# Causal attention scores on the whole TensorE array with the mask inside the operands, in place of half-array pairs with mask matmuls

## The chip, the cores and the metric

One NeuronCore of a Trainium2 chip runs the kernel. The metric is the time of one execution on the device in microseconds (us). Before the change three runs took 488.06, 492.08 and 492.96 us; the median is 492.08.

## The reference

Eight sequences of 512 tokens with 128 features pass through four residual layers. The third is the one whose scores change here.

```python
x = x + retention(layernorm(x))   # k*v scaled, cumulated over tokens, gated by sigmoid(r)
x = x + ffn(layernorm(x))         # sigmoid(r) * (relu(k)**2 @ Wv), r and k from token mixes
x = x + attention(layernorm(x))   # below
x = x + ffn(layernorm(x))         # same weights as the second

# attention, 16 heads of 8 features
scores = einsum('bhqd,bhkd->bhqk', q, k) / sqrt(8)
scores = scores - slope[h] * abs(pos_q - pos_k)      # ALiBi
scores = where(pos_q >= pos_k, scores, -inf)         # causal
out = softmax(scores) @ v ; out = out @ Wo + bo
```

## The kernel before

Each of the 8 batch elements is one unit of the pipeline. Its 16 heads are four groups of four heads (`G = 4`, `NG = 4`), so there are 32 groups. The time of a group is 12 steps. All engines walk the same steps (`ITERATIONS`, `slots`), and numbers in tables (`PE_STEP`, `DVE_STEP`, `ACT_STEP`, `POOL_STEP`, `SP_STEP`, `SLOT_STEP`, `DELAY_STEP`) say at which step an engine issues what; semaphores hold the data dependences. TensorE issues the scores of two steps at once (`scores(k)`, `scores(k + 1)` at even k), and then what else falls due: products with v, turned tiles, the linear stages of the other layers, which belong to other batch elements.

Scores are computed twice. The **first pass** (`first_pass`, L1247 ff.) makes scores with queries on partitions in the three banks `s1_bank`; VectorE reduces them to row maxima (`block_maxima`, L1004, L1006, L1010). The maxima of a group are turned (`turn_maxima`, L1278), split in two bf16 rows (`m_rows`, L1026 and L1028) and brought by DMA (`m_rows_in`, L551) into two rows of the operand `q_aug`. The **second pass** (`second_pass`, L1281 ff.) makes the scores with keys on partitions, the maximum already subtracted, in the two banks `s2_bank`; ScalarE takes the exponential (L786) to `pt`. Then `weigh_values` (L1319) multiplies with v, four heads side by side in 128x32 pieces of the array. A bank of 512 columns holds one unit: a query tile against all earlier keys, or two or four smaller pieces. There are ten units per pass and group (`P1_UNITS`, `P2_UNITS`).

An operand of the scores has 60 or 62 rows: 48 with the products of three bf16 parts of q and k, 12 for the ALiBi bias, and in the second pass 2 for the maximum. Heads 0 and 1 of a group lie on partitions 0 to 61, heads 2 and 3 on 64 to 125 (`half_of`), so that a matmul uses half the array's rows. The code takes units of both passes in turn, from different halves. The causal mask is a matmul of its own per unit, with 64 rows (`mask_first_pass` L1272, `mask_second_pass` L1303), over the one or two diagonal blocks of the bank, accumulated on the scores.

The bf16 parts go to DRAM (`parts_to_dram`, L561) and from there to the operand rows (`parts_to_rows`, L573): per group two DMAs for q and two for k. All these are issued by SyncE, one after another. `keep_busy` (L1159) issues matmuls without use where TensorE waits at the start and the end.

## Time and profile before

| | |
|---|---|
| median of 3 runs | 492.08 us |
| profiled execution | 495.21 us, span 493.4 us |
| TensorE matmul / weight load busy | 443.3 us (90%) / 235.8 us (48%) |
| VectorE, ScalarE, GpSimd busy | 363.4 (74%), 269.0 (55%), 202.0 (41%) |
| score matmuls, both passes | 1024, and 640 for the mask |
| exponentials | 320 of 128x512, 597 ns each |
| block maxima | 320 reductions of 128x512, 0.68 us each |
| DMA | 40657 packets, 32.33 MB, 66 GB/s over the span |

The chain that ended last goes through the last feed-forward layer of the last batch element and says nothing about the stretch in which the groups run; for that the busy times by stretch, the list of waits and the timeline of TensorE are read.

### The profile page before, as it was taken

To read this page: it belongs to the slowest core of one execution; us is meant where nothing else is said; L and a number is where in the kernel's file an instruction comes from. 1 tells how busy PE (TensorE), PEld (TensorE's weight loads), DVE (VectorE), ACT (ScalarE), POOL (GpSimd) and SP (SyncE) were. 2 spreads that over 40 slices of the span, in tenths; PEclk is the share of its full clock that TensorE was granted. 3 is DMA by queue.
4 is the path that set the end of the run, shared out by engine and by line. 5 is a ranking of instruction groups with operands and counts; after the bars stand their busy time and mean duration, and the time that the engine had idled before them with its cause. 6 is when DMAs were issued, how large, how long until landed. Compare 5 with 4: busy or idle time off the path is not lost. (4 is left out here: it accounts for less than half of the span.)

```text
span 493.4 us, 10273 instructions
## 1 busy us (share of the span) xinstructions
PE 443.3 (90%) x3800; PEld 235.8 (48%) x3800; DVE 363.4 (74%) x877; ACT 269.0 (55%) x494; POOL 202.0 (41%) x312
## 2 busy tenths in 40 slices
PE   8768679879999999999999998899999999989884
PEld 7537443434354545454545444444545444434353
DVE  7636448769689968997799779885999769775123
ACT  3220404456675767477656765567466855755521
POOL 3132565222638173817472656275444404003020
PEclk9989979779999999899989999999899999998897
DMA  8100363410134014410431042104220350000000
GB/s 175 34 22 1 86 187 92 140 34 23 27 104 130 24 33 119 117 37 24 130 111 42 25 128 92 40 23 120 62 81 24 106 153 3 3 24 2 1 23 21
DMA packets 40657, 32.33 MB, mean 66 GB/s; under 512 B 6968, under 2 KB 40120, under 8 KB 40504
## 3 DMA queue, kind: packets, MB, share of 16 engines
q1 hardware_dynamic: 39888, 31.15, 23.0%
q10 hardware_dynamic: 720, 0.53, 0.5%
q8 instruction: 30, 0.49, 0.4%
q14 instruction: 19, 0.16, 0.1%
HBM read 16.72 MB, written 14.68 MB: 64 GB/s over the span
## 5 line engine op out<-in xcount | busy, mean ns | idle before, releaser
L786 ACT ACTIVATE pt<-s_bank 128x512 f32<-128x512 f32 x320 | 176.1, 597 | 105.8 <-PE s_bank L1303 103.2
L1297 PE MATMUL s_bank<-q_aug,k_aug 62*128 62x384 bf16 (+3 forms) x512 | 109.2, 308 | 13.7 <-DMA q_aug<-m_rows 7.7
L1266 PE MATMUL s_bank<-k_aug,q_aug 60*128 60x384 bf16 (+3 forms) x512 | 107.5, 308 | 5.0 <-DMA k_aug<-k_dram 2.9
L1010 DVE TENSOR_REDUCE bmax<-s_bank 128x4 f32<-128x512 f32 x128 | 81.1, 682 | 27.9 <-PE s_bank L1272 27.5
L1319 PE MATMUL o_bank<-pt,v_aug 128*32 128x512 f32 (+3 forms) x1024 | 94.4, 466 | 0.2 <-ACT pt L786 0.2
L1004 DVE TENSOR_REDUCE negm<-s_bank 128x1 f32<-128x512 f32 x128 | 82.0, 680 | 12.0 <-PE s_bank L1272 12.0
L1303 PE MATMUL s_bank<-mq_b,mk_b 64*128 64x256 bf16 (+1 forms) x320 | 75.2, 256 | 0.0
L1272 PE MATMUL s_bank<-mk_b,mq_b 64*128 64x256 bf16 (+1 forms) x320 | 72.6, 256 | 0.0
L1266 PEld LDWEIGHTS s_bank<-k_aug,q_aug 60*128 60x128 bf16 x512 | 34.8, 95 | 73.2 <-issue 21.9
L1297 PEld LDWEIGHTS s_bank<-q_aug,k_aug 62*128 62x128 bf16 x512 | 34.4, 95 | 47.5 <-ACT pt L786 28.9
L1006 DVE TENSOR_REDUCE negm<-s_bank 128x2 f32<-128x512 f32 x64 | 40.9, 679 | 15.9 <-PE s_bank L1272 15.9
L1319 PEld LDWEIGHTS o_bank<-pt,v_aug 128*32 128x32 f32 x1024 | 22.8, 111 | 24.6 <-issue 16.1
L472 POOL TENSOR_TENSOR x<-dx_ffn,x 128x512 f32<-128x512 f32 x7 | 8.9, 1278 | 58.7 <-DVE dx_ffn L979 58.7
L641 POOL TENSOR_TENSOR rrms<-msq,neg_half 128x4 f32<-128x4 f32 x8 | 8.1, 1008 | 60.3 <-DVE msq L949 60.3
L1303 PEld LDWEIGHTS s_bank<-mq_b,mk_b 64*128 64x128 bf16 x320 | 28.8, 97 | 7.2 <-issue 1.2
L1272 PEld LDWEIGHTS s_bank<-mk_b,mq_b 64*128 64x128 bf16 x320 | 27.9, 96 | 0.5
L1159 PE MATMUL o_bank<-ones_f 128*128 128x128 f32 x194 | 26.0, 296 | 1.1 <-POOL ones_f L614 1.1
L1159 PEld LDWEIGHTS o_bank<-ones_f 128*128 128x128 f32 x194 | 25.3, 212 | 2.0 <-POOL ones_f L614 1.1
L444 POOL TENSOR_SCALAR xn_ffn<-x,nmean_ffn,rstd_ffn 128x128 f32<-128x128 f32 x56 | 24.3, 447 | 1.5
L472 POOL TENSOR_TENSOR dx_ffn<-dx_ffn,x 128x512 f32<-128x512 f32 x7 | 8.9, 1267 | 32.8 <-DVE dx_ffn L979 32.8
L628 POOL TENSOR_SCALAR ve_ffn<-mv_ffn 128x4 f32<-128x4 f32 x16 | 3.1, 193 | 45.5 <-DVE mv_ffn L861 44.4
L1163 PE MATMUL a_bank<-xnt_retention,wa 128*128 128x512 f32 x38 | 20.7, 628 | 0.6 <-DVE wa L914 0.3
(182 smaller groups left out, 726.2 us busy)
## 6 DMA issues: line engine op xcount, KB each, us to landing
q_dram<-qparts SPq DMA_DIRECT2D x48, 128.0 KB, 2.4
k_dram<-kparts SPq DMA_DIRECT2D x48, 128.0 KB, 2.4
q_aug<-q_dram SPq DMA_DIRECT2D x64, 96.0 KB, 2.4
k_aug<-k_dram SPq DMA_DIRECT2D x64, 96.0 KB, 2.5
x_in<-x SPq DMA_DIRECT2D x8, 256.0 KB, 3.0
q_aug<-m_rows SPq DMA_DIRECT2D x128, 2.0 KB
out<-dx_ffn SPq DMA_DIRECT2D x7, 256.0 KB, 2.3
k_aug<-aug_k SPq DMA_DIRECT2D x4, 112.0 KB
```

What stands on the lines that cost most here:

```text
L444: last = eng.tensor_scalar(xn[k][:, t, :], SRC[k][b % 2][:, t, :], nmean[k][:, t:t + 1], rstd[k][:, t:t + 1], ALU.add, ALU.mult)
L786: act.activation(pt[s % 2][:, a:a + T], s2_bank[i % 2][:], ACT.Exp).then_inc(exp_done, 1)
L1004: dve.tensor_reduce(negm[nxt][:, h, 3:4], bank[:], AX.X, ALU.max, negate=True).then_inc(s1_free, 1)
L1006: dve.tensor_reduce(negm[nxt][:, h:h + 2, 1:2].rearrange("p h o -> p (h o)"), bank[:].rearrange("p (h k) -> p h k", h=2), AX.X, ALU.max, n ...
L1010: dve.tensor_reduce(bmax[nxt][:, h].rearrange("p a c -> p (a c)")[:, 2:], bank[:].rearrange("p (j k) -> p j k", j=NT), AX.X, ALU.max).then ...
L1159: pe.matmul(bank[:, 0:P], ones_f[:], ones_f[:], start=True, stop=True)
L1163: pe.matmul(bank[:], weight, src, start=True, stop=True).then_inc(signal, 1)
L1266: pe.matmul(s1_of(b, g, i)[:, col:col + cols], q_aug[p][row:row + NKEY, slot, q * P:(q + 1) * P], k_aug[p][row:row + NKEY, slot, 0:cols], ...
L1272: pe.matmul(diagonals(s1_of(b, g, i), P1_DIAGONALS[q]), mq_b[half_of(h):half_of(h) + HALF, :], mask_blocks(mk_b, h, P1_DIAGONALS[q]), star ...
L1297: pe.matmul(s2_bank[i % 2][:, col:col + WIDTH[j]], k_aug[p][row:row + KROWS, slot, j * P:(j + 1) * P], q_aug[p][row:row + KROWS, slot, j * ...
L1303: pe.matmul(diagonals(s2_bank[i % 2], P2_DIAGONALS[j]), mk_b[half_of(h):half_of(h) + HALF, :], mask_blocks(mq_b, h, P2_DIAGONALS[j]), star ...
L1319: last = pe.matmul(o_bank[VW * h:VW * (h + 1), j * P:T], v_aug[p][:, j, head_of(g, h), :], pt[s % 2][:, a:a + w], start=(n == 0 and g % 2 ...
```

## The change

Each head gets its own slot and all 128 partitions of the operand (`q_aug`, `k_aug` are [128, 16, 512] in place of [128, 8, 512]). The rows are now: 48 with the bf16 parts, 2 for the maximum, 12 for the bias, 3 single mask rows (`SINGLES`) and 62 mask rows for pairs of places (`PAIRS`). A block below the diagonal uses the first 65 rows (`OFF_ROWS`), a block on the diagonal all 127 (`ROWS`), and the mask matmuls are gone. A unit is a diagonal matmul of 128 columns and, where there is one, an off-diagonal matmul of the rest, each with its own weight load. First pass and second pass now stand one after the other within a step. The rows for the maximum are zero in the first pass; they come from two zero rows in DRAM with the parts of q. The mask rows are written once for each of the two buffers by broadcast DMAs. The rows of maxima need two DMAs per group (four before), the operand rows two (four before). Of the tables, "weigh values 1" goes from 19 to 18, "operand rows 2" from 24 to 28, "operand rows 3" from 19 to 22, "load" from 38 to 32, "parts q" from 5 to 9, "parts k" from 14 to 11, and about thirty steps and delays of the linear stages move by one to fifteen steps; the fillers of `KEEP_BUSY` change too.

```diff
-            def first_pass(b, g, i, n):
+            def first_pass(b, g, i):
...
-                h, q = P1_UNITS[i][n]
-                col, cols = sum(P * (before + 1) for _, before in P1_UNITS[i][:n]), P * (q + 1)
-                row, slot = half_of(h), slot_of(ng, h)
-                pe.matmul(s1_of(b, g, i)[:, col:col + cols], q_aug[p][row:row + NKEY, slot, q * P:(q + 1) * P],
-                          k_aug[p][row:row + NKEY, slot, 0:cols], start=(n == 0), stop=False)
-
-            def mask_first_pass(b, g, i):
-
-                h, q = P1_UNITS[i][0]
-                pe.matmul(diagonals(s1_of(b, g, i), P1_DIAGONALS[q]), mq_b[half_of(h):half_of(h) + HALF, :],
-                          mask_blocks(mk_b, h, P1_DIAGONALS[q]), start=False, stop=True).then_inc(s1_full, 1)
+                reach(pe, s1_free, b, s1_at(b, g, i) - 2, NG * N1)
+
+                bank, col = s1_of(b, g, i), 0
+                for h, q in P1_UNITS[i]:
+                    slot, queries = slot_of(ng, h), slice(q * P, (q + 1) * P)
+                    if q:
+                        pe.matmul(bank[:, col:col + q * P], q_aug[p][0:OFF_ROWS, slot, queries],
+                                  k_aug[p][0:OFF_ROWS, slot, 0:q * P], start=True, stop=True)
+                    col += q * P
+                    last = pe.matmul(bank[:, col:col + P], q_aug[p][0:ROWS, slot, queries],
+                                     k_aug[p][0:ROWS, slot, queries], start=True, stop=True)
+                    col += P
+                last.then_inc(s1_full, 1)
...
+                bank, col = s2_bank[i % 2], 0
+                for h, j in P2_UNITS[i]:
+                    slot, keys, w = slot_of(g, h), slice(j * P, (j + 1) * P), WIDTH[j] - P
+                    last = pe.matmul(bank[:, col:col + P], k_aug[p][0:ROWS, slot, keys],
+                                     q_aug[p][0:ROWS, slot, keys], start=True, stop=True)
+                    col += P
+                    if w:
+                        last = pe.matmul(bank[:, col:col + w], k_aug[p][0:OFF_ROWS, slot, keys],
+                                         q_aug[p][0:OFF_ROWS, slot, (j + 1) * P:T], start=True, stop=True)
+                    col += w
+                last.then_inc(s2_full, 1)
...
-                    for u in range(2):
-                        row = HALF * u + NKEY + r
-                        sp.dma_start(dst[row:row + 1, 2 * g:2 * g + 2, :].rearrange("o h (i q) -> o (h i) q", q=P),
-                                     m_rows[p][r][2 * NT * u:2 * NT * (u + 1)]).then_inc(m_loaded[p], 16)
+                    sp.dma_start(dst[MROW + r:MROW + r + 1, G * g:G * (g + 1), :].rearrange("o h (i q) -> o (h i) q", q=P),
+                                 m_rows[p][r][:]).then_inc(m_loaded[p], 16)
...
+                for aug, mask in ((q_aug, mask_q), (k_aug, mask_k)):
+                    sp.dma_start(aug[p][SINGLE:ROWS],
+                                 mask.rearrange("r (o t) -> r o t", o=1).to_broadcast([ROWS - SINGLE, H, T]))\
+                      .then_inc(aug_in[p], 16)
...
-    "weigh values 1": 19,
+    "weigh values 1": 18,
```

TensorE, two steps with two units of each pass, between a linear stage of the attention layer and the turning of its output. In the program before, units of the passes stand in turn, each closed by a mask (L1266 first pass, L1297 second pass, L1272 and L1303 their masks):

```order
L1168 MATMUL c_bank<-wb,xnt_attention 128x128 x4
L1266 MATMUL s_bank<-k_aug,q_aug 128x512
L1297 MATMUL s_bank<-q_aug,k_aug 128x512
L1272 MATMUL s_bank<-mk_b,mq_b 128x128
L1303 MATMUL s_bank<-mq_b,mk_b 128x128
L1266 MATMUL s_bank<-k_aug,q_aug 128x512
L1297 MATMUL s_bank<-q_aug,k_aug 128x512
L1272 MATMUL s_bank<-mk_b,mq_b 128x128
L1303 MATMUL s_bank<-mq_b,mk_b 128x128
L1327 MATMUL o_bank<-id_f,o_sb 128x128 x4
```

The same place in the changed program (L1254 and L1257 are the first pass off and on the diagonal, L1280 and L1284 the second pass on and off it):

```order
L1168 MATMUL c_bank<-wb,xnt_attention 128x128 x4
L1254 MATMUL s_bank<-k_aug,q_aug 128x384
L1257 MATMUL s_bank<-k_aug,q_aug 128x128
L1280 MATMUL s_bank<-q_aug,k_aug 128x128
L1284 MATMUL s_bank<-q_aug,k_aug 128x384
L1254 MATMUL s_bank<-k_aug,q_aug 128x384
L1257 MATMUL s_bank<-k_aug,q_aug 128x128
L1280 MATMUL s_bank<-q_aug,k_aug 128x128
L1284 MATMUL s_bank<-q_aug,k_aug 128x384
L1310 MATMUL o_bank<-id_f,o_sb 128x128 x4
```

There are as many matmuls in this place, over 2048 columns in place of 2560, and one pass no longer alternates with the other matmul by matmul.

TensorE, where the units of 256 columns end and the products with v of key tile 1 (L1319, then L1302) follow. Before:

```order
L1303 MATMUL s_bank<-mq_b,mk_b 128x2x128
L1168 MATMUL a_bank<-wa,kvw 128x128 x4
L1319 MATMUL o_bank<-pt,v_aug 32x384 x4
L1266 MATMUL s_bank<-k_aug,q_aug 128x128
L1266 MATMUL s_bank<-k_aug,q_aug 128x384
```

And now:

```order
L1284 MATMUL s_bank<-q_aug,k_aug 128x128
L1302 MATMUL o_bank<-pt,v_aug 32x384 x4
L1168 MATMUL a_bank<-wa,kvw 128x128 x4
L1257 MATMUL s_bank<-k_aug,q_aug 128x128
L1254 MATMUL s_bank<-k_aug,q_aug 128x256
```

The products with v have changed places with the linear stage of the retention layer.

SyncE's DMA queue in one batch element, from the rows of maxima of group 1 to those of group 2 (L551), with the operand rows between them. Before:

```order
L551 DMA q_aug<-m_rows_0 1x8x128 x2
L551 DMA q_aug<-m_rows_1 1x8x128 x2
L573 DMA q_aug<-q_dram 48x2x512 x2
L573 DMA k_aug<-k_dram 48x2x512 x2
L573 DMA q_aug<-q_dram 48x2x512 x2
L573 DMA k_aug<-k_dram 48x2x512 x2
L573 DMA q_aug<-q_dram 48x2x512 x2
L573 DMA k_aug<-k_dram 48x2x512 x2
L573 DMA q_aug<-q_dram 48x2x512 x2
L573 DMA k_aug<-k_dram 48x2x512 x2
L551 DMA q_aug<-m_rows_0 1x8x128 x2
L551 DMA q_aug<-m_rows_1 1x8x128 x2
```

And now:

```order
L551 DMA q_aug<-m_rows_0 1x16x128
L551 DMA q_aug<-m_rows_1 1x16x128
L574 DMA q_aug<-q_dram 50x4x512
L574 DMA k_aug<-k_dram 48x4x512
L574 DMA q_aug<-q_dram 50x4x512
L574 DMA k_aug<-k_dram 48x4x512
L574 DMA q_aug<-q_dram 50x4x512
L574 DMA k_aug<-k_dram 48x4x512
L551 DMA q_aug<-m_rows_0 1x16x128
L551 DMA q_aug<-m_rows_1 1x16x128
L574 DMA q_aug<-q_dram 50x4x512
L574 DMA k_aug<-k_dram 48x4x512
```

Each pair of DMAs on two halves is one, and the operand rows of group 2 stand behind the maxima of group 2.

## Rows read from the trace of the kernel before

**Rows 1.** Busy us (and count) by engine, granted clock, DMA share, GB/s in one stretch

```profile
288.50:340.40 51.90, 48.27 (x447) 24.54 (x447) 42.91 (x104) 32.66 (x63) 27.07 (x42) 1.00 0.24 67
```

**Rows 2.** Waits of TensorE over the execution: total us, times, longest

```profile
PE s_bank L1297 <- DMA q_aug<-m_rows: 7.7, 9, 2.5
PE s_bank L1297 <- ACT pt L786: 5.0, 19, 0.7
```

**Rows 3.** Timeline of TensorE: start, us, engine, line, operation, names, shapes, count

```profile
317.92 0.39 PE L1266 MATMUL s_bank<-k_aug,q_aug 60*128 60x512 bf16 x1
317.92 0.39 PE L1297 MATMUL s_bank<-q_aug,k_aug 62*128 62x512 bf16 x1
...
318.57 0.66 PE L1327 MATMUL o_bank<-id_f,o_sb 128*128 128x128 f32 x4
...
320.55 0.39 PE L1266 MATMUL s_bank<-k_aug,q_aug 60*128 60x512 bf16 x1
...
321.25 1.12 PE L1163 MATMUL c_bank<-xk_ffn,wf 128*128 128x512 f32 x2
322.31 0.40 PE L1297 MATMUL s_bank<-q_aug,k_aug 62*128 62x384 bf16 x4
...
322.75 0.28 PE L1278 MATMUL s_bank<-id_f,negm 128*16 128x128 f32 x1
```

**Rows 4.** Timeline of TensorE, a stretch with units of 256 columns and what follows

```profile
323.96 0.28 PE L1266 MATMUL s_bank<-k_aug,q_aug 60*128 60x256 bf16 x1
...
324.72 1.16 PE L1168 MATMUL c_bank<-wf,k_relu_ffn 128*128 128x128 f32 x8
```

**Rows 5.** Timeline of TensorE, whole-array stages that follow one another

```profile
290.86 0.66 PE L1327 MATMUL o_bank<-id_f,o_sb 128*128 128x128 f32 x4
291.36 1.02 PE L1163 MATMUL a_bank<-xnt_retention,wa 128*128 128x512 f32 x2
...
340.15 1.12 PE L1163 MATMUL a_bank<-xnt_retention,wa 128*128 128x512 f32 x2
341.12 1.05 PE L1168 MATMUL c_bank<-wb,xnt_attention 128*128 128x128 f32 x8
```

**Rows 6.** Timeline of TensorE, matmuls one by one around 256 us

```profile
256.11 0.22 PE L1297 MATMUL s_bank<-q_aug,k_aug 62*128 62x128 bf16 x1
...
256.17 0.27 PE L1303 MATMUL s_bank<-mq_b,mk_b 64*128 64x256 bf16 x1
...
256.28 0.38 PE L1266 MATMUL s_bank<-k_aug,q_aug 60*128 60x512 bf16 x1
...
256.65 0.27 PE L1303 MATMUL s_bank<-mq_b,mk_b 64*128 64x256 bf16 x1
...
256.86 0.33 PE L1153 MATMUL a_bank<-id_f,xn_ffn 128*128 128x128 f32 x1
```

**Rows 7.** Timeline of TensorE, first matmul of a long stretch, and what follows it

```profile
419.32 0.23 PE L1266 MATMUL s_bank<-k_aug,q_aug 60*128 60x128 bf16 x1
...
423.81 0.28 PE L1278 MATMUL s_bank<-id_f,negm 128*16 128x128 f32 x1
```

**Rows 8.** Timeline of ScalarE in the same stretch

```profile
419.92 4.59 ACT L786 ACTIVATE pt<-s_bank 128x512 f32<-128x512 f32 x8
```

**Rows 9.** Timeline of SyncE's DMA issues, group 1 of one batch element

```profile
299.03 2.75 SPq L551 DMA_DIRECT2D q_aug<-m_rows  x4
301.87 0.86 SPq L573 DMA_DIRECT2D q_aug<-q_dram  x2
```

**Rows 10.** Timeline of TensorE, second-pass matmuls that waited for rows of maxima

```profile
302.89 0.39 PE L1297 MATMUL s_bank<-q_aug,k_aug 62*128 62x512 bf16 x1 [0.43 <-DMA q_aug<-m_rows]
...
439.74 0.39 PE L1297 MATMUL s_bank<-q_aug,k_aug 62*128 62x512 bf16 x1 [1.53 <-DMA q_aug<-m_rows]
```

**Rows 11.** DMA queue (packets, MB, share of 16 engines); first scores in TensorE's timeline

```profile
q1 hardware_dynamic: 39888, 31.15, 23.0%
...
68.49 0.61 PE L1266 MATMUL s_bank<-k_aug,q_aug 60*128 60x512 bf16 x2 [2.86 <-DMA k_aug<-k_dram]
```

More of the change, by code:

```diff
@@ L117 @@
 SP_STEP = {
-    "parts q": 5,
-    "parts k": 14,
+    "parts q": 9,
+    "parts k": 11,
     "operand rows 0": 17,
     "operand rows 1": 18,
-    "operand rows 2": 24,
-    "operand rows 3": 19,
-    "load": 38,
+    "operand rows 2": 28,
+    "operand rows 3": 22,
+    "load": 32,
     "store": 48,
@@ L132 @@
     "ffn1 0": -35,
[L133 to L135 removed]
+    "ffn1 1": -4,
+    "ffn1 2": 1,
+    "attention 0": 19,
     "attention 1": -6,
     "attention 2": 0,
[L138 removed]
+    "ffn2 5": 12,
     "ffn2 6": 16,
[L140 removed]
+    "ffn2 7": 32,
 }
@@ L187 @@
     "gate ffn ffn1": 37,
-    "split rest k": 11,
-    "statistics attention": -7,
+    "split rest k": 9,
+    "statistics attention": -8,
     "attention residual": 15,
@@ L218, with build @@
     "start": 16,
-    "turn weights": 12,
-    "turn retention 0": 1,
-    "retention k 0": 3,
-    "sum squares 0": 6,
-    "turn ffn1 0": 12,
-    "ffn r ffn1 0": 1,
-    "ffn v ffn1 0": 1,
-    "turn attention 0": 23,
-    "first pass 0": 22,
-    "turn heads 7": 1,
-    "turn ffn2 7": 14,
+    "turn weights": 15,
+    "turn retention 0": 9,
+    "sum squares 0": 8,
+    "turn ffn1 0": 11,
+    "ffn r ffn1 0": 1,
+    "ffn v ffn1 0": 2,
+    "turn attention 0": 27,
+    "first pass 0": 26,
+    "turn heads 7": 4,
+    "turn ffn2 7": 13,
     "ffn r ffn2 7": 1,
 }
-def build(nc, x, w_a, w_f, w_b, decay, ln_w, mu, b_cols, bo_row, ident, mask_q, mask_k, pos, aug_q, aug_k, out):
+def build(nc, x, w_a, w_f, w_b, decay, ln_w, mu, b_cols, bo_row, ident, mask_q, mask_k, pos, aug_q, aug_k, zero_rows, out):
     ctx = ExitStack()
@@ L569, in parts_to_rows @@
                 reach(sp, s2_full, b - 2, N2 * (g + 1), NG * N2)
-                for aug, dram in ((q_aug, q_dram), (k_aug, k_dram)):
-                    for u in range(2):
-                        first = head_of(g, 2 * u)
-                        sp.dma_start(aug[p][HALF * u:HALF * u + NSPLIT, 2 * g:2 * g + 2],
-                                     dram[p][:, :, first:first + 3:2].rearrange("s d h t -> (s d) h t"))\
-                          .then_inc(aug_loaded[p][g], 16)
+                if b < 2:
+                    sp.wait_ge(zeros_in, 16 * 2)
+                first = head_of(g, 0)
+                for aug, dram, rows in ((q_aug, q_dram, NSPLIT + 2), (k_aug, k_dram, NSPLIT)):
+                    sp.dma_start(aug[p][0:rows, G * g:G * (g + 1)], dram[p][:, first:first + 2 * G - 1:2])\
+                      .then_inc(aug_loaded[p][g], 16)
             def iteration(b):
@@ L1348, in scores @@
                 unit = unit_at(k) if live(NG * b + g + 1) else None
-                passes = [(*slot, i) for i in range(N2) for slot in due(SLOT_STEP["second pass"] + i, b, g, k)]
-                for n in range(2):
-                    if unit is not None:
-                        first_pass(b, g, unit, n)
-                    for slot in passes:
-                        second_pass(*slot, n)
                 if unit is not None:
-                    mask_first_pass(b, g, unit)
-                for *_, i in passes:
-                    mask_second_pass(i)
+                    first_pass(b, g, unit)
+                for i in range(N2):
+                    for slot in due(SLOT_STEP["second pass"] + i, b, g, k):
+                        second_pass(*slot, i)
             pe.wait_ge(fills, 4)
@@ L1448, in constants @@
             for h in range(G):
[L1449 to L1459 removed]
+                slot, s = slot_of(g, h), part[head_of(g, h)]
+                aug_q[4 * i, slot] = aug_q[4 * i + 1, slot] = s
+                aug_k[2 + 4 * i, slot], aug_k[2 + 4 * i + 1, slot] = lo, hi
+                aug_q[4 * i + 2, slot], aug_q[4 * i + 3, slot] = lo, hi
+                aug_k[2 + 4 * i + 2, slot] = aug_k[2 + 4 * i + 3, slot] = -s
+    place, tile = token % P, token // P
+    up, down = np.array([94, 31, -32, -95])[tile], np.array([-62, 1, 64, 127])[tile]
+    one, pair = np.array(SINGLES)[:, None], np.arange(PAIRS)[:, None]
+    mask_q = np.concatenate([
+        np.where(place == one, np.float32(2.0) ** up, 0),
+        np.where(place // 2 == pair, np.where(place % 2 == 0, np.float32(2.0 ** 43), np.float32(2.0 ** -43)), 0)])
+    mask_k = np.concatenate([
+        np.where(place > one, -np.float32(2.0) ** down, 0),
+        np.where(place // 2 > pair, np.float32(-2.0 ** 82),
+                 np.where(place == 2 * pair + 1, np.float32(-2.0 ** -4), 0))])
+    mask_q, mask_k = (m.astype(np.float32).astype(bf) for m in (mask_q, mask_k))
     return {
```

148 lines of the change are left out of this document (55 added, 93 removed).

## Prediction

> **What bounds the kernel now.** I read the busy time by stretches first. In 288.50 to 340.40 us, which is one batch element, TensorE is busy 48.27 of 51.90 us, VectorE 42.91, ScalarE 32.66 and GpSimd 27.07, at the full granted clock (2.4 GHz) [rows 1]. The list of TensorE's waits then says how little of that is waiting: over the whole execution 7.7 us for the rows of maxima (DMA `q_aug<-m_rows`) and 5.0 us for the exponentials are the two largest [rows 2]. So the kernel is bound by what TensorE has to issue, and the question is how long its score stretches and their surroundings last. Durations in the timeline contain the latency of a matmul; cost is read from one start to the next.
>
> Three things are seen there. **Pairs.** A first-pass matmul on one half of the array and a second-pass one on the other start together (317.92 both) [rows 3]. The stretch that they open has four units, two of each pass, with 2048 operand and 512 mask columns, and takes 0.65 us (to 318.57). In the same way 320.55 to 321.25 is 0.70 [rows 3] and 323.96 to 324.72, with masks of 256 columns, 0.76 [rows 4]. Where only one pass has work, two of its units still pair: 322.31 to 322.75, 0.44 us [rows 3]. **Changes of the array's form.** A 512-column linear stage (two instructions) takes 341.12 - 340.15 = 0.97 us ahead of another whole-array stage, and 1.06 us (321.25 to 322.31) ahead of scores [rows 3, 5]: going from 128x128 to a half-array matmul costs 0.09 us. The way back costs the same: 256 columns take 0.11 us (256.17 to 256.28), but a transpose follows them only after 0.20 (256.65 to 256.86) [rows 6]. **Weight loads.** After a 128-column bf16 matmul the next one, with other weights, starts 0.055 us later (256.11 to 256.17), which is its own streaming time: the load is hidden [rows 6].
>
> **The change part by part.** (1) Columns. Per group of heads and pass, ten banks of 512 columns and 2048 mask columns become ten banks of 512 without mask. But nothing runs in pairs any more: at 0.11 us per 256 columns [rows 6] a bank costs 0.213 us and a few ns for each matmul, so four banks cost 0.88 us where a paired stretch took 0.65 to 0.76, and two banks 0.44 where the one-pass stretch took 0.44. (2) Form. The scores now have the form of the linear stages; only the products with v (128x32) still change it. Each border between scores and a whole-array stage gives back 0.09 us, and with it the first weight load of that stage, which now stands exposed: of the 0.97 us a second instruction of 512 float32 columns needs 0.43 (twice the bf16 time), so the first takes 0.54, 0.11 of it load; four transposes take 291.36 - 290.86 = 0.50, at 0.11 each 0.06 of it load [rows 5].
>
> Now the 22 score stretches from 290.21 to 340.15 (rows 3 and 4 show one of each usual kind; the rest are counted in the same timeline), new minus old, with what stands at their borders:
> - 512 + 512, between linear stages, 2: 0.88 - (0.65 + 0.09 + 0.06) = +0.08, so +0.15.
> - 512 + 384/128, 4: three at 0.88 - (0.70 + 0.09 + 0.11) = -0.02; the one behind products with v keeps its border and exposes its own first load (0.055): +0.1 in all.
> - second pass alone, ahead of the turned maxima, 4: 0.44 - 0.44 - 0.09, so -0.4.
> - 256 + 256, 4: next to products with v 0.88 + 0.09 - (0.76 + 0.09) = +0.12, twice; the others +0.07 and -0.08: +0.2.
> - first pass alone, 4: between two products with v +0.15 (own border and load), twice; the others 0 and -0.20: +0.1.
> - Four stretches that wait inside. Their columns grow under the wait. For example 419.32 to 423.81 takes 4.49 us and would need 3.07 for its columns [rows 7]; eight exponentials lie in it end to end, 4.59 us [rows 8]. Such a one keeps its length and gives up only what stands at its borders, 0.15 each: -0.6.
>
> Sum: -0.45 us for one batch element. Eight elements, and the thin part from 389 us on with more stretches of the last kind: about **-4.5 us**. The ends are +4 (no wait covers the growth: four stretches a batch element with 0.15 more on each side) and -9 (all stretches after 389 us covered).
>
> (3) Rows of maxima. Four DMAs per group become two, each of twice as many pieces. Four take 2.75 us to issue (from 299.03), 0.69 each [rows 9], and TensorE starts at 302.89 on what they bring, after waiting; at 439.74 it has waited 1.53 us [rows 10]. If the issue time goes with the number of DMAs, the last lands 1.3 us earlier: of the nine waits, 7.7 us with 2.5 in the longest [rows 2], at most 6.5 us can go; if it goes with the pieces, 0. Two operand DMAs of 96 pieces each take 0.86 us [rows 9], less apiece than one of 8 pieces, so the number counts: I take **-5**. Less stands ahead of them in the queue too (group 2's operand rows now follow the maxima's). (4) Set-up. The masks now are rows of the operands: four DMAs of 65 x 16 rows of 1 KB, 4160 packets. Today's 39888 packets take 23.0% of 16 engines, 46 ns each [rows 11], so these take 12 us; they are issued in the first 13 us and the first scores start at 68.49 [rows 11], which covers them (uncovered they would cost 12). The first operand rows are two issues of 0.43 for four: **-0.5**, one x load that now precedes them taken off. The fillers added (25 for 17, 27 for 23, 26 for 22 instances at three places) stand where TensorE waits: 0 to +1. The moved steps of the other engines change their order by a place or two; VectorE has 9 us to spare in 52: 0, with 3 either way.
>
> Sum against the profiled execution: 495.2 (span 493.4) - 4.5 - 5 - 0.5 = 485.2. The median of the three runs is 3.1 lower, 492.1, which makes 482; what I rounded off at the borders goes the same way, so I say **481**.
>
> **The rivals.**
> *Slower: the weight load is not hidden in the whole array.* Every score matmul has its own weights, and 40 a group (20 a pass) have 128 columns, which stream in 0.055 us: 1280 in all. The bf16 loads of these rows are half-array ones; the only loads of 128x128 are float32, and such a load stood exposed with 0.11 us [rows 5]. If a bf16 load in the whole array took 0.11, each of those matmuls would cost 0.055 more: 70 us, less some 20 that waits cover: 530 us. From 8 ns a matmul on (10 us over 1280) the gain is gone. Against it: a bf16 load moves half the bytes, and took half the time on 62 rows. Chance 0.14.
> The Trainium skill, TensorE: Matmul & The Clock Gate, section Back-to-back issue gap, gives about 81 ns for each matmul of 128 columns in a sustained stream of load and matmul. The trace disagrees so far, with 55 ns; no row shows it for 127 operand rows. By the page's figure the estimate would be 1280 x 0.026 = 33 us more, some 510 us.
> *No change: pairs and borders cancel, and the maxima's rows land no sooner.* The sum of (1) and (2) is a small difference of large terms, and at 42.91 us VectorE may take over the waits. Then 488 to 496. Chance 0.22.
> *More gain: all stalls end together.* The other ends of (1) to (4), -9, -6.5 and -3 for the moved steps, with the set-up's half: 495.2 - 19 - 3.1 = 473, and 466 with shorter stretches of low clock behind stalls. Chance 0.14.
> *Slower by the moved steps*: one stall of 1 us more per batch element where products with v now stand ahead of the linear stage: 8 us on a sum that loses the 5 of (3) too, 494 to 500. Against it: their exponentials are those of units 6 and 7, a stretch back. Chance 0.06.
>
> **How the numbers follow.** The forecast, 475 to 487, has 0.44. Faster by over 1% (below 487.2; 1% is about what a measurement here can tell from no change): 0.44 + 0.14 = 0.58. Within 1%: 0.22. Slower: 0.14 + 0.06 = 0.20. The range 467 to 500 leaves out the unhidden loads (0.14) and the tail of the gain (0.04).
>
> **What would show it.** Columns: score matmuls of 128 columns 0.055 us apart and of 384 columns 0.16, a stretch of four banks 0.88 us. If the 128-column ones are 0.08 or 0.11 apart, the first rival holds. Borders: a 512-column linear stage ahead of scores takes 0.97 us, not 1.06. Waits: TensorE's wait for `q_aug<-m_rows` falls from 7.7 to below 3 us, with two issues of 0.69 per group; if they take over 1 us each, (3) is wrong. Long stretches stay near 4.5 us. The prediction is wrong if VectorE or the exponentials become TensorE's wait in ordinary stretches, or if the first scores start after 69 us.

## The result, and the profile after

The changed kernel takes **487.40 us** (median of 20 runs, 485.04 to 494.45) against 490.93 us (median of 20 runs) before: a ratio of **0.9937, 95% interval 0.9916 to 0.9958**. That is 0.6% faster, a real gain but a quarter of the 2.2% forecast. In time it is 3.1 us of 491 by the ratio, where the prediction's sum had 10.

The profiled execution after has a span of 483.2 us; the one before that the prediction read had 493.4. For the comparisons by stage I use a second profile of the kernel before (span 490.3), in which three of the four periods between retention scans are 50.4 us. It still is one execution against one, and the one after is the fastest of its 20 (485.04 us): of the 7.1 us between the two spans some 4 are the choice of executions and not the change.

The list of TensorE's waits after, to be read beside [rows 2]:

```profile
PE s_bank L1257 <- DVE bmax L1010: 6.7, 6, 1.3
PE a_bank L1194 <- ACT kw L739: 6.0, 7, 1.7
...
PE s_bank L1280 <- DMA q_aug<-m_rows: 0.6, 1, 0.6
```

The wait for the rows of maxima fell from 7.7 to 0.6 us, as forecast. In its place stand two that were not: 6.7 us for VectorE's block maxima (`bmax`; 1.6 in the first profile of before), and 6.0 us for ScalarE's square (`kw`; 3.1 before).

The waits do not tell where the time went. The span cut in three does: from the first exponential to the fifth group, the ordinary batch elements, and the thin rest. First the second profile of before, then the profile after. The columns are those of [rows 1].

```profile
85.88:135.16 49.28, 44.66 (x401) 21.44 (x398) 37.89 (x89) 28.95 (x54) 17.84 (x29) 0.90 0.23 65
135.16:352.89 217.73, 208.82 (x1913) 107.30 (x1912) 185.43 (x453) 138.50 (x260) 116.07 (x179) 0.98 0.27 74
352.89:490.00 137.11, 122.47 (x1100) 59.85 (x1096) 89.55 (x192) 78.75 (x145) 32.49 (x45) 0.93 0.15 42
```

```profile
85.17:131.27 46.10, 42.98 (x415) 25.97 (x413) 37.74 (x90) 28.92 (x54) 15.23 (x27) 0.96 0.30 62
131.27:350.52 219.25, 207.87 (x1981) 134.25 (x1978) 185.78 (x446) 138.31 (x259) 116.96 (x177) 1.00 0.35 75
350.52:483.00 132.48, 117.48 (x1145) 72.85 (x1145) 91.18 (x200) 77.38 (x145) 34.35 (x50) 0.99 0.21 44
```

In these two executions both ends gained: 3.2 us in the first part, 4.6 in the last. TensorE's idle time fell in the first part by 1.5 us (49.28 - 44.66 to 46.10 - 42.98) and not in the last; the rest is busy time, shorter at a higher granted clock (0.96 for 0.90 and 0.99 for 0.93 of 2.4 GHz). How much of that belongs to the change and how much to the executions is not shown. The middle, where I had forecast 0.45 us less for each batch element, **lost** 1.5 us. How regular that is shows in VectorE's scans, one per batch element: count, least, middle and greatest duration in ns, and when the first and the last began. Before (second profile), then after:

```profile
L935 DVE TENSOR_TENSOR_SCAN k_sb<-dcol,kvw x5: 1224/1224/1225, 140.3 to 342.2; 128x512 f32<-128x512 f32 x5
```

```profile
L935 DVE TENSOR_TENSOR_SCAN k_sb<-dcol,kvw x5: 1725/1726/1729, 136.8 to 341.2; 128x512 f32<-128x512 f32 x5
```

Four periods in 201.9 us are 50.5 us each before (three of them are 50.4), and four in 204.4 are 51.1 after: +0.6 to +0.7 us where -0.45 was forecast. The same line shows something no step of mine had: the scan itself takes 1.73 us and no longer 1.22.

One such place after the change, with what VectorE does and what GpSimd does beside it:

```profile
239.01 1.73 DVE L935 TENSOR_TENSOR_SCAN k_sb<-dcol,kvw 128x512 f32<-128x512 f32 x1
...
246.54 1.13 DVE L959 SCALAR_TENSOR_TENSOR x<-a_bank,rrms,x_in 128x128 f32<-128x128 f32 x4 [0.36 <-PE a_bank L1168]
...
248.90 2.45 DVE L1010 TENSOR_REDUCE bmax<-s_bank 128x4 f32<-128x512 f32 x4
```

```profile
238.50 1.16 POOL L477 TENSOR_TENSOR kparts<-kres,kparts 128x512 bf16<-128x512 f32 x1
```

From 236.97 us on VectorE has a single gap (0.36 us) before the block maxima. TensorE stands at both ends of that chain:

```profile
242.64 1.05 PE L1194 MATMUL a_bank<-ones_f,kw 128*128 128x1 f32 x8 [0.73 <-ACT kw L739]
...
249.62 0.23 PE L1257 MATMUL s_bank<-k_aug,q_aug 127*128 127x128 bf16 x1 [1.32 <-DVE bmax L1010]
```

The steps that could be read off the score stretches came out mostly as forecast where they concern loads and columns. A 512-column linear stage with the start and the end of the four banks behind it, and two matmuls of 128 columns:

```profile
210.22 1.02 PE L1163 MATMUL a_bank<-xk_ffn,wf 128*128 128x512 f32 x2
211.08 0.33 PE L1254 MATMUL s_bank<-k_aug,q_aug 65*128 65x384 bf16 x1
...
211.97 0.60 PE L1310 MATMUL o_bank<-id_f,o_sb 128*128 128x128 f32 x4
...
256.25 0.22 PE L1254 MATMUL s_bank<-k_aug,q_aug 65*128 65x128 bf16 x1
256.31 0.22 PE L1257 MATMUL s_bank<-k_aug,q_aug 127*128 127x128 bf16 x1
```

128-column matmuls with 127 and 65 operand rows start 0.055 to 0.06 us apart, so their weight loads are hidden, as they were for 62 rows [rows 6]. Four banks take 0.89 us (211.08 to 211.97; forecast 0.88). This linear stage takes 0.86 us (from 210.22), where 1.06 stood before [rows 3]: the border of 0.09 and the first load of 0.11 are both gone. That is not so everywhere. The stage above stands behind a 384-column matmul. Behind a 128-column one some 0.05 or 0.1 us of the first load stands exposed, here 0.1:

```profile
224.66 0.22 PE L1280 MATMUL s_bank<-q_aug,k_aug 127*128 127x128 bf16 x1
224.72 1.12 PE L1163 MATMUL c_bank<-xnt_attention,wb 128*128 128x512 f32 x2
225.69 0.22 PE L1280 MATMUL s_bank<-q_aug,k_aug 127*128 127x128 bf16 x1
```

That stage takes 0.97 us (224.72 to 225.69), and another one 0.91 (from 214.65). With one matmul per unit the split is the same: 0.86 us behind 512 columns, 0.91 and 0.96 behind 128. Why it is once 0.05 and once 0.1 is not shown. The prediction's sum took the load off with the border, whatever stood ahead.

SyncE's issues (start, us, count) and the first scores, which answer to [rows 9] and [rows 11]:

```profile
244.94 1.17 SPq L551 DMA_DIRECT2D q_aug<-m_rows  x2
246.22 0.46 SPq L574 DMA_DIRECT2D q_aug<-q_dram  x1
```

```profile
68.94 0.34 PE L1254 MATMUL s_bank<-k_aug,q_aug 65*128 65x384 bf16 x1 [4.26 <-DMA k_aug<-k_dram]
```

Two issues of 0.59 us stand where four of 0.69 stood. The first scores start at 68.94 (68.49 before), and the first exponential at 85.17 (85.32): the added set-up is hidden.

### The profile page after: what moved, and what is told of

It is laid out like the page before. It is cut to its first block and busy times, and to the rows that moved or that the text cites. A ratio compares the mean times of both kernels' runs of the same rounds, so it can differ in the third digit from the quotient of the medians.

```text
span 483.2 us, 10488 instructions
## 1 busy us (share of the span) xinstructions
PE 436.5 (90%) x3968; PEld 286.0 (59%) x3968; DVE 364.4 (75%) x877; ACT 267.7 (55%) x494; POOL 204.1 (42%) x312
## 5 line engine op out<-in xcount | busy, mean ns | idle before, releaser
L1254 PE MATMUL s_bank<-k_aug,q_aug 65*128 65x128 bf16 (+2 forms) x384 | 97.8, 277 | 5.7 <-DMA k_aug<-k_dram 4.3
L1257 PE MATMUL s_bank<-k_aug,q_aug 127*128 127x128 bf16 x512 | 96.2, 223 | 7.1 <-DVE bmax L1010 6.7
L1280 PE MATMUL s_bank<-q_aug,k_aug 127*128 127x128 bf16 x512 | 95.9, 221 | 5.6 <-ACT pt L786 3.4
L1284 PE MATMUL s_bank<-q_aug,k_aug 65*128 65x256 bf16 (+2 forms) x384 | 97.1, 274 | 0.0
L1302 PE MATMUL o_bank<-pt,v_aug 128*32 128x512 f32 (+3 forms) x1024 | 88.8, 442 | 0.0
L1257 PEld LDWEIGHTS s_bank<-k_aug,q_aug 127*128 127x128 bf16 x512 | 49.5, 99 | 33.7 <-DVE bmax L1010 14.1
L1280 PEld LDWEIGHTS s_bank<-q_aug,k_aug 127*128 127x128 bf16 x512 | 49.6, 98 | 30.4 <-ACT pt L786 22.1
L1254 PEld LDWEIGHTS s_bank<-k_aug,q_aug 65*128 65x128 bf16 x384 | 38.0, 100 | 27.5 <-DVE m_rows L1028 7.5
L1284 PEld LDWEIGHTS s_bank<-q_aug,k_aug 65*128 65x128 bf16 x384 | 37.3, 97 | 4.3 <-issue 4.0
L1302 PEld LDWEIGHTS o_bank<-pt,v_aug 128*32 128x32 f32 x1024 | 22.1, 108 | 15.0 <-issue 11.2
L450 POOL TENSOR_TENSOR kw<-k_sb,w_table 128x512 f32<-128x512 f32 x7 | 8.9, 1270 | 35.1 <-ACT k_sb L719 35.1
```

The source lines that it names most:

```text
L1254: pe.matmul(bank[:, col:col + q * P], q_aug[p][0:OFF_ROWS, slot, queries], k_aug[p][0:OFF_ROWS, slot, 0:q * P], start=True, stop=True)
L1257: last = pe.matmul(bank[:, col:col + P], q_aug[p][0:ROWS, slot, queries], k_aug[p][0:ROWS, slot, queries], start=True, stop=True)
L1280: last = pe.matmul(bank[:, col:col + P], k_aug[p][0:ROWS, slot, keys], q_aug[p][0:ROWS, slot, keys], start=True, stop=True)
L1284: last = pe.matmul(bank[:, col:col + w], k_aug[p][0:OFF_ROWS, slot, keys], q_aug[p][0:OFF_ROWS, slot, (j + 1) * P:T], start=True, stop=True)
L1302: last = pe.matmul(o_bank[VW * h:VW * (h + 1), j * P:T], v_aug[p][:, j, head_of(g, h), :], pt[s % 2][:, a:a + w], start=(n == 0 and g % 2 ...
```

## The experiments

Every ratio is to the kernel before, timed on the same chip; "after" is the changed kernel, 0.9937.

### The layout and the steps apart

Three kernels take the change apart. The first has the new layout with all tables of steps and fillers of the kernel before.

```diff
-    "weigh values 1": 18,
+    "weigh values 1": 19,
...
-    "split rest q": 8,
+    "split rest q": 6,
...
-    "turn attention 0": 27,
+    "turn attention 0": 23,
```

> The changed kernel with every table of steps, delays and fillers as in the kernel before. If the new layout of the scores is what brings the measured 0.6%, and the moved steps little (theory A), the ratio to before stays at 0.990 to 0.997. If the new layout alone costs time and the steps were fitted to take it back (theory B), the ratio is 1.00 to 1.02.

Measured: 494.72 us, ratio **1.0057** (1.0022 to 1.0091). That is theory B: the layout alone, two row DMAs included, is slower, and the refit of the steps is worth 1.2% on it.

The second has the layout of before with the new tables.

> The kernel before with the changed kernel's tables of steps, delays and fillers. Theory A (steps matter little): ratio 0.997 to 1.003. Theory B (the steps are worth 1% or more on their own): 0.985 to 0.995, or, if they suit only the new layout, 1.005 to 1.02.

Measured: 500.02 us, ratio **1.0154** (1.0118 to 1.0190). The new steps are no improvement in themselves; they fit the new layout. In this kernel too the five scans are long, 1.92 us.

The third is the changed kernel with four DMAs for the rows of maxima, as before.

```diff
                 for r in range(2):
-                    sp.dma_start(dst[MROW + r:MROW + r + 1, G * g:G * (g + 1), :].rearrange("o h (i q) -> o (h i) q", q=P),
-                                 m_rows[p][r][:]).then_inc(m_loaded[p], 16)
+                    for u in range(2):
+                        first = G * g + 2 * u
+                        sp.dma_start(dst[MROW + r:MROW + r + 1, first:first + 2, :].rearrange("o h (i q) -> o (h i) q", q=P),
+                                     m_rows[p][r][2 * NT * u:2 * NT * (u + 1)]).then_inc(m_loaded[p], 16)
```

> The changed kernel with the rows of maxima brought by four DMAs per group again. If the fall of TensorE's wait for these rows from 7.7 to 0.6 us is what was gained, and nothing took its place, this gives back 4 to 7 us (ratio 1.002 to 1.008 to before). If the wait is only replaced by others (block maxima, sums of squares), it costs under 2 us (ratio 0.993 to 0.998), though the wait for the rows comes back with 3 to 8 us in the profile.

Measured: 496.28 us, ratio **1.0077** (1.0040 to 1.0115). TensorE's waits and SyncE's issue in it:

```profile
PE s_bank L1282 <- DMA q_aug<-m_rows: 7.3, 11, 1.3
```

```profile
249.87 2.75 SPq L553 DMA_DIRECT2D q_aug<-m_rows  x4
```

Halving these DMAs is worth 1.0077 - 0.9937 = 1.4%, 6.9 us, a little more than the wait that it takes away (7.3 to 0.6). It was forecast at 5. The period stays at 51.1 us here too: the gain lies in the two ends. What is left of the change without this step, columns, borders, set-up and moved steps together, is 1.0077, **+3.8 us**, where the prediction had -4.5 and -0.5. That is the term to explain.

### The kernel before, once more

> The kernel before, unchanged, for a second profile. The first profiled execution was 495.2 us against a median of 490.9, the one of the changed kernel 485.0 against 487.4. If the short batch at 85 to 137 us (51.6 us before, 46.1 after) is a matter of low clock in one execution, this profile has 46 to 50 us there.

Measured: 492.13 us, span 490.3. This is the second profile used above; it waits 5.1 us for the rows of maxima where the first one waited 7.7, and its first part takes 49.3 us where the first one's took 51.6 (85.32 to 136.88), inside the 46 to 50 that were expected.

### Does VectorE hide what TensorE saves?

In both layouts VectorE was given less to do.

```diff
-                for t in range(NT):
-                    last = dve.bn_stats(st[k][:, t, :], SRC[k][p][:, t, :])
+                last = dve.bn_stats(st[k][:, 0, :], SRC[k][p][:, 0, :])
...
-                    last = dve.bn_aggr(mv[k][:, t, :], st[k][:, t, :])
+                    last = dve.bn_aggr(mv[k][:, t, :], st[k][:, 0, :])
...
-                dve.tensor_tensor_scan(state[:], dcol[:, 3:4].to_broadcast([P, T]), kvw[:], 0.0, ALU.mult, ALU.add)\
+                dve.tensor_tensor_scan(state[:, 0:P], dcol[:, 3:4].to_broadcast([P, P]), kvw[:, 0:P], 0.0, ALU.mult, ALU.add)\
```

> The changed kernel with less work on VectorE: of each statistics only the first tile is read (its sums stand in for the other three), and the retention scan covers 128 of its 512 columns, so statistics and state are wrong for the rest and the output is not the reference's. Theory V (in each batch element VectorE, which in the changed kernel works from 236.97 to 248.90 us without a break, decides when the square sums and the block maxima come, and the PE time that the whole array saves is lost in front of it): the waits of 1.3 us at L1257 and 0.7 us at L1194 go, each batch element gains 1.2 to 2 us, the time is 470 to 478 us, and the ratio to the lightened kernel of before, which waits less for VectorE, is below 0.985. Theory P (PE is what bounds both kernels, and the longer stretches of the whole array cost it what the borders give back): both lightened kernels gain alike, and their ratio stays at 0.99 to 1.00.

> The kernel before with the same work left out on VectorE (statistics of one tile in four, 128 of the scan's 512 columns), output again not the reference's. Theory V: little to gain, 484 to 489 us, since here the square sums wait 0.64 us and the maxima hardly at all. Theory P: it gains as much as the changed kernel does without that work.

Measured: 475.32 us (ratio 0.9700, 0.9649 to 0.9751) and 478.62 us (0.9744, 0.9686 to 0.9802). The work left out of VectorE is worth 2.4 and 2.6%: it is on the path of both kernels, where theory V had 484 to 489 us for the one of before. The quotient of the two is 0.9955 by the ratios, give or take some 0.008, as theory P had it (0.99 to 1.00) and not below 0.985. So theory V, that VectorE alone hides a saving of TensorE, is refuted. One batch element of each, before first:

```profile
195.55:244.70 49.15, 47.88 (x446) 24.51 (x446) 40.27 (x92) 32.56 (x62) 27.12 (x42) 1.00 0.27 77
```

```profile
193.94:243.65 49.71, 48.34 (x462) 31.18 (x462) 40.39 (x94) 32.55 (x62) 27.02 (x42) 1.00 0.36 77
```

The new layout is 0.56 us longer with VectorE lightened as well. One thing still differs on VectorE: the shortened scans take 0.92 us after and 0.42 before. So the comparison is made on TensorE alone. I divided one period of each, from scan to scan (187.12 to 236.29 before, 185.43 to 235.13 after), by what TensorE was doing, each piece from its first start to the next one's, and took out the recorded idle time (1.25 us before, 1.36 after): scores 16.84 us before and 19.70 after (+2.86), all other stages but the products 20.71 and 18.37 (-2.34), products with v 10.38 and 10.28 (-0.10). The net is **+0.42 us a batch element** where I had -0.45. In eight elements that is 3.4 us. That this is near the +3.8 that the third kernel left is partly chance, for the +3.8 also holds the long scans, the set-up and all moved steps.

Where the 0.9 us went shows by kind of stretch (us, from the same timelines; the last column is an experiment below). A stretch's length contains its border to what follows, if it has one:

| stretch | before | forecast | after | after, one matmul per unit |
|---|---|---|---|---|
| 512 + 512, 8 matmuls | 0.655 | 0.88 | 0.885 | 0.865 |
| 512 + 384/128, 10 matmuls | 0.71 to 0.78 | 0.88 | 0.90 to 0.91 | 0.87 to 0.91 |
| 256 columns, 16 matmuls, then products with v (before in two of four) | 0.765 | 0.88 or 0.97 | 1.01 to 1.03 | 0.96 to 0.98 |
| second pass alone, 6 matmuls | 0.441 | 0.44 | 0.455 | 0.438 |
| first pass alone, then products with v (before in three of four) | 0.440, once 0.605 | 0.44 or 0.59 | 0.547, once 0.569 | 0.53, once 0.59 |

Two things are in it. A matmul costs more than its columns by more than I took: (885 - 853) / 8 = 4 ns and (455 - 427) / 6 = 5 ns, where 0.88 for four banks meant some 3 ns for each of eight, and many stretches have 10 or 16. And there is the border to the products with v. Before first, then after, both with VectorE lightened:

```profile
242.88 0.40 PE L1265 MATMUL s_bank<-k_aug,q_aug 60*128 60x128 bf16 x4
243.11 0.28 PE L1271 MATMUL s_bank<-mk_b,mq_b 64*128 64x256 bf16 x2
243.32 0.86 PE L1318 MATMUL o_bank<-pt,v_aug 128*32 128x128 f32 x16
```

```profile
241.65 0.22 PE L1256 MATMUL s_bank<-k_aug,q_aug 127*128 127x128 bf16 x1
...
242.05 0.22 PE L1256 MATMUL s_bank<-k_aug,q_aug 127*128 127x128 bf16 x1
242.20 0.86 PE L1301 MATMUL o_bank<-pt,v_aug 128*32 128x128 f32 x16
```

Whole-array scores need 0.55 us ahead of the products with v (128x32), which is their 0.455 and 0.09 more: the last matmul, of 128 columns, is followed after 0.15 us (242.05 to 242.20) and not after 0.055. Half-array scores pay the same. Their two masks of 256 columns start together at 243.11, 256 columns take 0.11 us [rows 6], and the products start after 0.21. The 0.44 us of such a stretch are some 0.33 for its columns, which run in pairs, and that border. So the change gives back no border towards the products; it gives back those between scores and whole-array stages alone. Eight stretches in each batch element now stand directly ahead of products, and my sum had the 0.09 in four of them. Not all of the difference is lost: where a moved step puts the products behind the scores, the linear stage that stood there before (1.09 us) takes 1.00.

### What a matmul costs

The changed kernel with one matmul per unit instead of two.

```diff
-                    if q:
-                        pe.matmul(bank[:, col:col + q * P], q_aug[p][0:OFF_ROWS, slot, queries],
-                                  k_aug[p][0:OFF_ROWS, slot, 0:q * P], start=True, stop=True)
-                    col += q * P
-                    last = pe.matmul(bank[:, col:col + P], q_aug[p][0:ROWS, slot, queries],
-                                     k_aug[p][0:ROWS, slot, queries], start=True, stop=True)
-                    col += P
+                    last = pe.matmul(bank[:, col:col + (q + 1) * P], q_aug[p][0:ROWS, slot, queries],
+                                     k_aug[p][0:ROWS, slot, 0:(q + 1) * P], start=True, stop=True)
+                    col += (q + 1) * P
```

> The changed kernel with every score unit as one matmul with all 127 operand rows instead of one of 65 rows beside the diagonal block and one of 127 on it: 128 score matmuls per batch element instead of 224, the same 40960 columns. The mask's rows then act beside the diagonal too, so scores there are masked wrongly and the output is not the reference's. Theory S (a matmul in a score stretch costs some 4.5 ns beyond its columns, which I had sized at 3): 96 matmuls fewer are 0.4 us less of TensorE per batch element, a stretch of four whole banks takes 0.87 us instead of 0.885, one with four units of 256 columns 0.98 instead of 1.02; where TensorE bounds, the time falls by 2 to 3.5 us, ratio 0.987 to 0.990. Rival V (the place where VectorE bounds takes it up): stretches as short, but waits for the block maxima and the square grow by the same amount and the ratio stays at 0.994. Rival D (the extra matmuls cost nothing): stretches unchanged.

Measured: 483.25 us, ratio **0.9859** (0.9818 to 0.9901), 0.8% better than the changed kernel and a little beyond theory S. Its scans and its longest wait:

```profile
L935 DVE TENSOR_TENSOR_SCAN k_sb<-dcol,kvw x5: 1782/1785/1785, 135.2 to 338.8; 128x512 f32<-128x512 f32 x5
```

```profile
PE s_bank L1253 <- DVE bmax L1010: 9.1, 8, 1.4
```

The table's last column confirms theory S: eight matmuls fewer save about 48 ns, four 20 to 30, and TensorE's busy time in one batch element falls by 0.37 us (48.39 to 48.02), 4 ns for each of 96. But the period falls only from 51.1 to 50.9 us ((338.8 - 135.2) / 4), half of what is saved, while the scans grow to 1.79 us and the wait for block maxima to 9.1. In the ordinary batch elements rival V takes the other half. The total gained more than the periods show, outside them.

### The scan beside GpSimd

One moved step put back in the changed kernel:

```diff
-    "split rest q": 8,
+    "split rest q": 6,
```

> The changed kernel with one moved step put back in its old place: GpSimd again splits q ahead of the product of keys and table, so that the split of k is done before VectorE's scan starts. Theory C (a collision that the moved step makes: in each ordinary batch element the scan takes 1.73 us beside GpSimd's subtraction of k's parts, where it took 1.23 us alone, and VectorE has no gap until the block maxima that TensorE waits for): the five scans of batch elements 3 to 7 take 1.23 us again, TensorE's wait for the square falls by 0.5 us a batch element, the period falls from 51.1 to about 50.6 us, and the whole is 2.5 us faster than the changed kernel, ratio to the kernel before about 0.989. Theory P (the longer score stretches on TensorE alone are what ate the gain): scans of 1.23 us too, but the period stays at 51.1 and the ratio at 0.994.

Measured: 485.81 us, ratio **0.9909** (0.9874 to 0.9943). The interval overlaps that of the changed kernel; the trace is clearer. GpSimd and the five scans:

```profile
234.48 1.16 POOL L477 TENSOR_TENSOR kparts<-kres,kparts 128x512 bf16<-128x512 f32 x1
```

```profile
L935 DVE TENSOR_TENSOR_SCAN k_sb<-dcol,kvw x5: 1224/1224/1225, 136.8 to 339.2; 128x512 f32<-128x512 f32 x5
```

```profile
PE s_bank L1257 <- DVE bmax L1010: 7.1, 6, 1.3
...
PE a_bank L1194 <- ACT kw L739: 3.5, 7, 1.7
```

The subtraction now ends before the scan starts, all five scans take 1.22 us, and the period is (339.2 - 136.8) / 4 = 50.6 us, 0.5 less, as theory C said to the tenth. The wait for the square falls by 2.5 us; the one for the block maxima stays. The median of this kernel is 1.6 us below that of the changed one, but only the period tells the two apart.

With all of VectorE's work in place, one batch element each of the kernel before (second profile), of the changed kernel and of this one:

```profile
190.67:241.07 50.40, 48.12 (x451) 24.51 (x446) 42.91 (x103) 32.64 (x62) 27.08 (x41) 1.00 0.29 79
```

```profile
187.93:239.01 51.08, 48.39 (x465) 31.16 (x463) 43.25 (x103) 32.56 (x62) 27.02 (x42) 1.00 0.37 75
```

```profile
187.44:238.03 50.59, 48.42 (x465) 31.19 (x464) 42.77 (x104) 32.58 (x62) 27.08 (x41) 1.00 0.35 75
```

TensorE is busy 0.3 us longer in the new layout, with or without the long scan. It idles 2.28 us before, 2.69 in the changed kernel and 2.17 here: the scan costs idle time, the scores cost busy time. With scans alike the new layout is 0.2 us a batch element longer, not 0.42, since it idles a little less.

The other way round, in the kernel before, the same step moved late:

```diff
-    "split rest q": 6,
+    "split rest q": 9,
```

> The kernel before with GpSimd's split of q moved from step 6 to step 9, behind the product of keys and table, as the changed kernel has it; nothing else is moved. Theory C (a scan beside GpSimd's subtraction of k's parts is slowed): the split of k now ends at about 244.4 where the scan begins at 243.1, the five scans of batch elements 3 to 7 take 1.7 to 1.9 us instead of 1.23, and VectorE, with a gap of only 0.46 us between there and the block maxima, passes 0.2 to 0.7 us of it on: 1 to 3.5 us slower, ratio 1.002 to 1.007. Rival Q (only the late parts of q matter, in the DMA queue): scans of 1.23 us, and the time changes only if SyncE's issues come late for the operand rows.

Measured: 491.48 us, ratio 1.0017 (0.9986 to 1.0047), no difference that can be told (in its one profile the periods are 50.7 to 50.9 us, against 50.4). The two operations do overlap, but the scan is not the one that suffers:

```profile
241.58 2.06 POOL L482 TENSOR_TENSOR kparts<-kres,kparts 128x512 bf16<-128x512 f32 x1
```

```profile
241.47 1.22 DVE L935 TENSOR_TENSOR_SCAN k_sb<-dcol,kvw 128x512 f32<-128x512 f32 x1
```

The scan began 0.11 us ahead of the subtraction and kept its 1.22 us; the subtraction took 2.06 instead of 1.16. My expectation had the loser wrong: it took the scan to lose always. What holds is that the one that starts second pays. With GpSimd first, an overlap of 0.65 us costs the scan 0.50 (238.50 + 1.16 - 239.01 is the overlap), and in the old layout with new steps 0.84 costs 0.69.

The Trainium skill, SBUF — State Buffer, section Who interferes with whom, says that a VectorE instruction with two inputs in SBUF contends with a GpSimd instruction that reads SBUF, over a shared port pair that is an exclusive lock, and that issue order decides who blocks. By that rule the second to start is held up; the traces agree in both orders, though the cost is 0.15 us less than the overlap where the scan comes second.

### The order of the products with v

```diff
-    "weigh values 1": 18,
+    "weigh values 1": 19,
```

> The changed kernel with the second products with v (weigh values 1) back at step 19, behind the linear stage of their place. Theory C (the products ahead of the retention's output product delay it by 0.78 us, hence VectorE's residual, statistics and block maxima, and take away 0.78 us of what TensorE could do meanwhile): the wait for the block maxima falls from 1.3 us to under 0.5 us a batch element; the output product is now held by the mean squares, which VectorE finishes at 244.99, 0.35 us before its present start, so 0.3 to 0.4 us a batch element are gained and with the other three groups of products 1 to 3 us in all, ratio 0.988 to 0.992. Theory P: order of the products does not matter, ratio 0.994.

Measured: 487.68 us, ratio **0.9943** (0.9910 to 0.9975), no different from the changed kernel. The place of above, in this kernel:

```profile
247.24 1.16 PE L1168 MATMUL a_bank<-wa,kvw 128*128 128x128 f32 x8 [0.41 <-DVE msq L949]
...
251.52 0.23 PE L1257 MATMUL s_bank<-k_aug,q_aug 127*128 127x128 bf16 x1 [0.44 <-DVE bmax L1010]
```

The wait for the maxima falls from 1.32 to 0.44 us, as theory C said, but nothing is gained: 0.41 us comes back as a wait for the mean squares, 0.3 as a longer wait for `xn_ffn` (3.0 us in the whole execution instead of 1.5), and TensorE's busy time in the element is 0.25 us longer (48.64 for 48.39). The period stays at 51.1. The order of the products decides mostly under which name TensorE waits.

> The changed kernel with both steps back (split of q first, second products with v at 19). Theory C: the two add up and more, since the mean squares that hold the output product come 0.5 us earlier: 0.9 to 1.3 us a batch element, 481 to 484 us, ratio 0.980 to 0.985. Theory P: no better than either alone, 0.99 or above.

Measured: 485.87 us, ratio 0.9904 (0.9875 to 0.9934), the same as with the split of q alone (0.9909). The two do not add up to more, and theory C is wrong in this half.

### The fillers

The changed kernel with the old numbers of filler matmuls.

> The changed kernel with the table of filler matmuls (KEEP_BUSY) of the kernel before, all other steps as changed. The refit of all steps together was worth 1.2% on the new layout. Theory F (a good part of it is the clock that the fillers hold at both ends): with the old numbers the first stage after the first scores (from the first exponential to the fifth group, 46.1 us at a granted clock of 0.96) goes back toward 48 to 49 us at 0.90 to 0.93, and the last 130 us toward 135 at 0.95, in all 3 to 6 us slower than the changed kernel, ratio 1.000 to 1.006, with the period of 51.09 us unchanged. Rival W (the clock follows from the shorter waits for the rows of maxima, not from the fillers): both parts stay within 1 us, ratio 0.992 to 0.996.

Measured: 488.53 us, ratio 0.9975 (0.9946 to 1.0004), between the two expectations. That is 0.4% above the changed kernel, with intervals that overlap. In its profile the first exponential comes at 86.22 us instead of 85.17 and the fifth group at 133.97 instead of 131.27; from there to the last batch element's thin part both need 219.2 us, and the end is 1 us shorter. So theory F is right for the first part (47.7 us at a granted clock of 0.93, for 46.1 at 0.96) and wrong for the end. Fillers may be a third of what the refit brought; most of that 1.2% was not taken apart further and stays open.

## Why the prediction was wrong

**The forecast, 481 us, was 6 us too low**, and the gain a quarter of the one named. The time lies in the range of 467 to 500 and just outside the likeliest case's 475 to 487. Step by step:

- *Columns and form, (1) and (2), -0.45 us per batch element, -4.5 in all: the step that failed.* Both halves were large and the difference small, as the "no change" rival said. With VectorE lightened the difference measures +0.42 us a batch element. Right were the streaming time and the 0.09 us given back at each border between scores and whole-array stages. Mis-sized was the cost per matmul beyond its columns, 4 to 8 ns instead of 3, some 0.4 us over 224 matmuls. The other half of the miss, some 0.5 us, lies in borders and first loads: eight stretches stand ahead of products with v and keep that border, where the sum had four, and the first load of a linear stage stays exposed behind a 128-column matmul (0.91 and 0.97 us instead of 0.86). How these two share the 0.5 is not taken apart. In the full kernels TensorE's busy time is up by 0.3 us a batch element, so there too the sign is wrong.
- *"The kernel is bound by what TensorE has to issue": true in part only.* Work left out of VectorE took 2.6% off the kernel of before. A period there is 50.4 us and 49.2 with VectorE lightened.
- *Rows of maxima, (3), -5 us: right in kind, undersized.* The wait fell from 7.7 to 0.6 us; putting the DMAs back costs 6.9 us.
- *Set-up, (4), -0.5 us: about right.* The first exponential comes 0.15 us earlier than in the first profile of before and 0.7 earlier than in the second.
- *Moved steps, 0 ± 3: wrong as a zero.* I wrote that VectorE had 9 us to spare in 52. It had, over the whole element, but at most 0.5 us between the retention's scan and the block maxima. The late split of q made five scans 0.5 us longer in just that place, 2.5 us by the periods, and 0.3% by the ratios, whose intervals overlap. Other moved steps helped: all of them together are worth 1.2% on this layout (1.0057 to 0.9937).
- *First rival, weight loads not hidden: false.* Matmuls of 128 columns with 127 rows start 54 to 60 ns apart, a few of them up to 68. The 81 ns of the Trainium skill (TensorE: Matmul & The Clock Gate, Back-to-back issue gap) are not seen in this stream either.
- *Fourth rival, products with v ahead of the linear stage: false as a cost.* The wait of over 1 us per batch element did appear, at L1257, and it fell to 0.44 with the order put back, but the time did not move.
- *"VectorE may take over the waits"*, half a sentence in the second rival, did come true: it is one of the two signs that I gave for a wrong prediction. It deserved a term of its own.

Added up: +3.4 for scores and borders by the lightened kernels, +2.5 for the scans and -6.9 for the row DMAs are -1.0, and the remaining -2.1 of the measured -3.1 would belong to the set-up, the other moved steps and the fillers. With the scores at the +0.2 us a batch element that the full periods show, it is +1.6, +2.5 and -6.9, and the remainder is -0.3. The effects are not independent, as TensorE's longer stretches and VectorE's waits partly run side by side; the remainder is no measurement.

## What to carry to other kernels

When a change swaps one large cost for another, count instructions and borders in each kind of stretch before trusting a difference of 1%: here a few ns more for each of 224 matmuls, and borders and first loads of 0.05 to 0.1 us that were not given back, turned the sign. Slack has a place: look at the busiest run of an engine between two of its consumers, not at its share of a period. And when a step moves on GpSimd or VectorE, look at what the other one runs beside it, and which starts first.

## What I had not expected of the hardware

- The step to 128x32 products costs 0.09 us behind whole-array scores as behind half-array ones (0.15 us after a 128-column matmul, 0.21 after a pair of 256-column ones). A stretch of paired matmuls hides it in its length.
- A float32 weight load of 128x128 is hidden behind a 384-column bf16 matmul (stage of 0.86 us) and stands exposed in part or whole behind a 128-column one (0.91 and 0.97), though both fill the whole array.
- A scan and a GpSimd subtraction over 128x512 hold each other up: 1.73 and 1.92 us instead of 1.22 for the scan that starts second, 2.06 instead of 1.16 for the subtraction that starts second.
- Waits moved without time: with the order of two stages, TensorE's idle time moved from block maxima to mean squares and `xn_ffn`, and a little of it to busy time, with the period unchanged within 0.05 us.
